# A spline graph convolution: pieces of the first layer taken ahead of the base blocks, sums in column groups, ramp hats

## What was changed

The first piece pairs, seven of them and always all seven, are now computed before the base blocks, with hats made for 56 tiles at once. One piece is added to PSUM in each turn of the base loop, and the gather stage as a block of its own is gone. The 25 rows of a tile's sums now go to one of four groups of 32 output columns (tile number modulo four); ScalarE copies each group out, to the columns of its tiles, with zeros for the others, and the weights are held four times, at rows 0, 32, 64 and 96. The weighting takes the weights as the stationary operand and the sums as the moving one, so the rows come out turned, both blocks of a pair in one bank, and a transpose turns them back. The hats of the first and the last layer are made by clamping to the knots and subtracting neighbours; in the last layer the coordinates are kept in units of the knots. The rounds past the seventh, which this input does not have, keep a loop of their own.

```diff
-            first_layer(nc, sb, ps, sem, held, locals())
-            gather_overflow(nc, sb, ps, sem, (*node_sems, 1), held, iota, blocks, over, rounds, ov_lo, ov_hi, inv_degree, bt1, hid)
+            first_layer(nc, sb, ps, sem, held, locals(), (*node_sems, 1))
...
+def ramps(ch, parts, knee, up):
+    v, ts = ch.eng, slice(parts[0][0].start, parts[-1][0].stop)
+    for to, at, _ in parts:
+        ch.did(v.tensor_scalar(knee[:, to, :, 1], at, 1.0, None, ALU.min))
+        ch.did(v.tensor_scalar(knee[:, to, :, 2], at, 1.0, 2.0, ALU.max, ALU.min))
+        ch.did(v.tensor_scalar(knee[:, to, :, 3], at, 2.0, 3.0, ALU.max, ALU.min))
+        t = ch.did(v.tensor_scalar(knee[:, to, :, 4], at, 3.0, None, ALU.max))
+    ch.need(t)
+    t = ch.did(v.scalar_tensor_tensor(out=up[:, ts], in0=knee[:, ts, :, 0:KS], scalar=1.0, in1=knee[:, ts, :, 1:KS + 1],
+                                      op0=ALU.add, op1=ALU.subtract))
+    ch.need(t)
+    for to, _, taken in parts:
+        t = ch.did(v.scalar_tensor_tensor(out=up[:, to, 0, :], in0=taken.unsqueeze(2).to_broadcast([P, to.stop - to.start, KS]), scalar=1.0,
+                                          in1=up[:, to, 0, :], op0=ALU.min, op1=ALU.mult))
+    return t
...
+    ALWAYS = 7
+    OB = 2 * ALWAYS
+    BATCH = OB // 2 * OT
+    CG = 4
+    KK = KS * KS
...
+        sum_ps = ps("sum_ps", [P, 2, 512], F32, c)
+        row_ps = ps("row_ps", [P, 512], F32, c)
+        turned_bank = ps("turned_ps1", [P, 512], F32, c)
+        add_ps = ps("add_ps1", [P, 4 * 512], F32, c)
+        mini_ps = turned_bank[:, 2 * P:2 * P + OB * OT]
...
-            sp.dma_start(wt1[:, :], g["w1"].rearrange("(a b) i f -> a (b i f)", b=KS)).then_inc(w_in, 16)
+            sp.dma_start(rec[:, BASE:BASE + OB * OT, :], s[:, BASE:BASE + OB * OT, :]).then_inc(rec_o_in, 16)
+            sp.wait_ge(block_ready, 1)
+            for q in range(CG):
+                sp.dma_start(wt1[q * Q:q * Q + KK, :], g["w1"].rearrange("(a b) i f -> a (b i f)", b=KS)).then_inc(w_in, 16)
...
-            nc.vector.memset(blocks[:, :, :], 0.0)
-            nc.vector.memset(no_x[:, :], 0.0)
-            nc.vector.memset(over[:, :, :], 0.0).then_inc(const_done, 1)
-            nc.vector.memset(ovn[:, :], 0.0)
...
+            nc.vector.memset(wt1[:, :], 0.0)
+            ch.need(ch.did(nc.vector.memset(of_block[:, :], 0.0)))
+            dve.sem_inc(block_ready, 1)
+            nc.vector.memset(knee[:, :, :, 0], 0.0)
+            ch.did(nc.vector.memset(knee[:, :, :, KS], float(KS - 1)))
...
+            def make(ch, c0, at, tiles):
+
+                e = bass.ds(at, tiles)
                 dve.wait_ge(hat2_ready, c0 + 1)
-                t = hats(ch, rec[:, e, A0:A0 + D], [P, count * tiles, D, KS], g["hat_consts"], up, down, hat, rec[:, e, ROW])
+                t = ramps(ch, [(slice(0, tiles), rec[:, e, A0:A0 + D], rec[:, e, ROW])], knee, hat)
                 ch.need(t)
...
+            def spread_piece(ch, b, v, done):
+
+                b = bass.ds(b, 1)
+                nc.vector.tensor_tensor(hot[:, v, :], iota[:, :], g["ov_lo"][:, b].to_broadcast([P, P]), ALU.is_equal)
+                t = ch.did(nc.vector.tensor_tensor(hi[:, v, :], iota[:, 0:NT], g["ov_hi"][:, b].to_broadcast([P, NT]), ALU.is_equal))
+                ch.need(t)
+                nc.vector.tensor_tensor(spread[:, v], over[:, b, :].to_broadcast([P, NT, F]),
+                                        hi[:, v, :].unsqueeze(2).to_broadcast([P, NT, F]), ALU.mult).then_inc(done, 1)
...
+            dve.wait_ge(rec_o_in, 16)
+            for m in range(2):
+                make(ch, m * (OB // 2), BASE + m * BATCH, BATCH)
+                for i in range(OB // 2):
+                    n = m * (OB // 2) + i
+                    cross(n, n % 2, i, OT)
+                    if n == 2:
+                        dve.wait_ge(mini_ready, 1)
+                        name_pieces(ch, slice(0, OB), OB, 0)
+            dve.wait_ge(turned_copied, ALWAYS + 1)
+            spread_piece(ch, OB - 2, 0, s_spread)
+            spread_piece(ch, OB - 1, 1, s_spread_last)
+            start, per = ch.n, HATS + 1
             with dve.Fori(0, PAIRS) as it:
                 ch.turn(start, it, per)
-                make(it, it * 2, it * (2 * TPB), 2, TPB)
+                dve.wait_ge(rec_in, (it + 1) * 16)
+                make(ch, base_c(it, 0), it * (2 * TPB), 2 * TPB)
                 for u in range(2):
-                    cross(it * 2 + u, u, u, TPB)
+                    cross(base_c(it, u), u, u, TPB)
+                dve.wait_ge(s_added, it + 1)
+                spread_piece(ch, it, 0, s_spread)
             ch.close(start, PAIRS, per)
...
+            dve.wait_ge(turned_copied, ALWAYS + PAIRS + 2)
+            dve.wait_ge(s_added_all, 1)
+            dve.wait_ge(small_in, 16 * 9)
+            node_done(ch, add_ps[:, 0:NT * F].rearrange("p (t f) -> p t f", f=F))
...
+            for n in range(OB):
+                spread(n // (OB // 2), n, n % 2, n % (OB // 2), OT, of_mini, NM)
             with pool.Fori(0, PAIRS) as it:
                 for u in range(2):
-                    spread(it, it * 2 + u, u, u, TPB, of_block, NQ)
-            spread(PAIRS, PAIRS * 2, 0, 0, TPB, of_block, NQ)
+                    spread(it + 2, base_c(it, u), u, u, TPB, of_block, NQ)
+            spread(PAIRS + 2, base_c(PAIRS, 0), 0, 0, TPB, of_block, NQ)
 
...
-                    h, jj = divmod(j, tiles // 2)
-                    last = nc.tensor.matmul(sum_ps[0:KS * KS, v, h, jj * n:(jj + 1) * n], hat01[:, v, j, :],
+                    jj, q = divmod(j, CG)
+                    last = nc.tensor.matmul(sum_ps[q * Q:q * Q + KK, v, jj * n:(jj + 1) * n], hat01[:, v, j, :],
                                             hat2[:, v, j * n:(j + 1) * n], start=True, stop=True)
                 last.then_inc(sum_ready, 1)
 
-            def weigh(c, v):
+            def weigh(c, w, of, us):
 
                 hold(pe, sums_copied, c + 3, held["pe"])
-                hold(pe, row_copied, c + 1, held["pe"])
                 for k in range(KS):
-                    last = nc.tensor.matmul(row_ps[:, v, 0:FH], sums[:, v, :, k],
-                                            wt1[:, k * FH:(k + 1) * FH], start=(k == 0), stop=(k == KS - 1))
+                    for u in us:
+                        last = nc.tensor.matmul(row_ps[u * F:(u + 1) * F, 0:P], wt1[:, k * F:(k + 1) * F], of[:, u, k, :],
+                                                start=(k == 0), stop=(k == KS - 1))
                 last.then_inc(row_ready, 1)
 
+            def turn(w, us):
+
+                hold(pe, rows_copied, w + 1, held["pe"])
+                hold(pe, turned_copied, w + 1, held["pe"])
+                k = slice(0, len(us) * F)
+                nc.tensor.transpose(turned_bank[:, k], rows_t[k, :], ident[k, k]).then_inc(turned, 1)
+
+            def add_piece(n, some, first, done):
+
+                if some[0] == banks[0]:
+                    hold(pe, s_spread if done is s_added else s_spread_last, n + 1, held["pe"])
+                v = 0 if done is s_added else 1
+                for b0, b1 in some:
+                    last = nc.tensor.matmul(add_ps[:, b0 * F:b1 * F], hot[:, v, :],
+                                            spread[:, v, b0:b1, :].rearrange("p t f -> p (t f)"), start=first, stop=done is s_added_all)
+                if some[-1] == banks[-1]:
+                    last.then_inc(done, 1)
+
+            def name_pieces(at, many):
+
+                nc.tensor.matmul(mini_ps[:, 0:many * OT], first_of[:, :], rec[:, at, ROW], start=True, stop=True).then_inc(mini_ready, 1)
+
+            both = (0, 1)
+            add(0, 0, OT, NM)
+            add(1, 1, OT, NM)
+            pe.wait_ge(block_ready, 2)
+            name_pieces(slice(BASE, BASE + OB * OT), OB)
+            for w in range(ALWAYS):
+                if w + 1 < ALWAYS:
+                    add(2 * w + 2, 0, OT, NM)
+                weigh(2 * w + 1, w, sums_o, both)
+                if w + 1 < ALWAYS:
+                    add(2 * w + 3, 1, OT, NM)
+                if w == 0:
+                    hold(pe, mini_taken, 1, held["pe"])
+                turn(w, both)
+            add_piece(0, banks, True, s_added)
             with pe.Fori(0, PAIRS) as it:
-                for u in range(2):
-                    add(it * 2 + u, u, TPB, NQ)
-                for u in range(2):
-                    weigh(it * 2 + u, u)
-            add(PAIRS * 2, 0, TPB, NQ)
-            weigh(PAIRS * 2, 0)
+                for u in both:
+                    add(base_c(it, u), u, TPB, NQ)
+                add_piece(it + 1, banks[0:2], False, s_added)
+                weigh(base_c(it, 1), it + ALWAYS, sums, both)
+                add_piece(it + 1, banks[2:], False, s_added)
+                turn(it + ALWAYS, both)
+            add(base_c(PAIRS, 0), 0, TPB, NQ)
+            weigh(base_c(PAIRS, 0), PAIRS + ALWAYS, sums, (0,))
+            turn(PAIRS + ALWAYS, (0,))
...
```

(152 more changed lines are left out.)

194 lines of the change are left out of this document (51 added, 143 removed).

## The program it belongs to

```python
def spline_basis(pseudo):                      # D = 3, KS = 5, S = 8
    pos = pseudo * (KS - 1)
    i0 = jnp.clip(jnp.floor(pos), 0, KS - 2).astype(jnp.int32)
    frac = pos - i0
    basis = jnp.prod(jnp.where(combos[None] == 1, frac[:, None, :], 1.0 - frac[:, None, :]), axis=-1)
    idx = jnp.sum((i0[:, None, :] + combos[None]) * strides[None, None, :], axis=-1)
    return (basis, idx)

def spline_conv(x, row, col, basis, idx, W, b):
    z = jnp.einsum('ni,kio->nko', x, W).reshape(N * K, Fout)
    msg = jnp.einsum('es,eso->eo', basis, z[col[:, None] * K + idx])
    out = jax.ops.segment_sum(msg, row, num_segments=N)
    deg = jax.ops.segment_sum(jnp.ones_like(msg[:, 0]), row, num_segments=N)
    return out / jnp.maximum(deg, 1.0)[:, None] + b

h = jax.nn.elu(spline_conv(jnp.ones((N, 1)), row, col, basis, idx, stn1_w, stn1_b))   # first layer, 64 wide
h = jax.nn.elu(spline_conv(h, row, col, basis, idx, stn2_w, stn2_b))                  # second layer, 64 wide
h = jax.nn.elu(h @ stn3_w + stn3_b)
t = h @ stn4_w + stn4_b
basis2, idx2 = spline_basis(jnp.clip(pseudo + t[col] - t[row], 0.0, 1.0))
out = layernorm(x + spline_conv(x, row, col, basis2, idx2, conv_w, conv_b))           # last layer, 32 wide
```

## Where the time went without the edit

| what | value |
|---|---|
| median of three runs | 3414.33 us (3410.61 to 3415.72) |
| the profiled execution | 3409.05 us, its span 3407.3 us |
| mean granted TensorE clock | 0.794 |
| edge placement | 0 to 1179 us |
| first layer, base loop (first hats 1191.9, last `blocks` copy 1334.1) | 1179 to 1334 us |
| first layer, seven pairs of pieces (last `over_rows` copy 1404.5) | 1334 to 1405 us |
| gather stage, 14 additions, one every 2.80 us from 1417.4 to 1445.4 | 1405 to 1458 us |
| node stage and store | 1458 to 1474 us |
| second layer | 1474 to 2767 us |
| small layers and last layer | 2767 to 3407 us |
| busy in the base loop (155 us): TensorE, VectorE, GpSimd | 125.9, 124.7, 55.3 us |
| one piece pair: VectorE hats, GpSimd spread, ScalarE `sums` copies | 2.1, 2.7, 1.6 us |
| last layer, five hat operations of a pair | 3003.76 to 3008.24 us |

### One profiled run, no edit

One profiled execution on the slowest core, in us unless ns is written; L12 is line 12 of the kernel. 1 busy time (PEld: TensorE's weight loads), 2 busy tenths in 40 slices (PEclk: granted clock), 3 DMA queues, 4 the chain that ended last, 5 costly groups with the idle time before them and its releaser, 6 DMA issues. The chain is left out here.

```text
span 3407.3 us, 72341 instructions
## 1 busy us (share of the span) xinstructions
PE 2161.5 (63%) x24783; PEld 1805.5 (53%) x24783; DVE 1592.7 (47%) x4323; ACT 1420.8 (42%) x2524; POOL 2156.6 (63%) x2135
## 2 busy tenths in 40 slices
PE   3363453554543089837777777777777757888886
PEld 2353443443533088615555555555655536777775
DVE  9863443444443186532222322223223237777775
ACT  6242332322322011024554564555545625666654
POOL 0077777777777632156777777777777615777772
PEclk9976666666665556768999999999989968999998
DMA  2000000000000010021112221222122112222221
GB/s 90 1 3 3 3 3 3 3 3 3 3 3 3 13 34 0 0 61 43 51 46 53 51 52 46 52 50 52 45 52 52 47 13 27 28 28 28 28 28 20
DMA packets 217990, 95.75 MB, mean 28 GB/s; under 512 B 195283, under 2 KB 198638, under 8 KB 217578
## 3 DMA queue, kind: packets, MB, share of 16 engines
q0 software_dynamic: 63904, 47.85, 7.6%
q1 hardware_dynamic: 153666, 42.88, 5.6%
q10 hardware_dynamic: 260, 2.56, 0.2%
HBM read 68.52 MB, written 25.00 MB: 27 GB/s over the span
## 5 line engine op out<-in xcount | busy, mean ns | idle before, releaser
L540 POOL DMA_INDIRECT slots<-record,slot_i x784 | 761.5, 971 | 403.9 <-issue 246.9
L1486 POOL DMA_INDIRECT feattwo<-table,index x800 | 807.6, 1010 | 257.6 <-issue 237.5
L1376 PE MATMUL agg_pstwo<-aparttwo,basistwo 128*125 128x256 f32 x1600 | 450.5, 436 | 230.7 <-ACT aparttwo L1286 149.8
L1376 PEld LDWEIGHTS agg_pstwo<-aparttwo,basistwo 128*125 128x125 f32 x1600 | 333.3, 217 | 343.8 <-issue 287.8
L410 PE MATMUL row_bc<-ident,col_row 128*128 128x128 f32 x791 | 158.5, 363 | 448.5 <-ACT col_lo_b L382 447.0
L1738 POOL DMA_INDIRECT t_far<-t_nodes,t_index x296 | 361.1, 1220 | 90.2 <-issue 90.2
L410 PEld LDWEIGHTS row_bc<-ident,col_row 128*128 128x128 f32 x791 | 132.1, 197 | 453.7 <-issue 453.5
L1169 DVE TENSOR_TENSOR basistwo<-hat01two,uptwo 128x500 f32<-128x500 f32 x200 | 133.9, 680 | 475.7 <-PE agg_pstwo L1376 472.2
L1286 ACT COPY aparttwo<-feattwo 32x256 f32<-32x256 f32 x800 | 321.0, 401 | 9.5
L1394 PEld LDWEIGHTS rows_pstwo<-aggtwo,wttwo 125*64 125x64 f32 x9728 | 287.9, 138 | 60.3 <-issue 60.3
L1394 PE MATMUL rows_pstwo<-aggtwo,wttwo 125*64 125x64 f32 x9728 | 292.0, 222 | 41.9 <-ACT aggtwo L1292 26.4
(11 more groups left out here) (312 smaller groups left out, 3740.2 us busy)
## 6 DMA issues: line engine op xcount, KB each, us to landing
feattwo<-table,index POOLq DMA_INDIRECT x800, 2.4
x_slots<-x_part SPq DMA_DIRECT2D x25, 512.0 KB, 2.7
apart<-x_slots SPq DMA_DIRECT2D x400, 32.0 KB
slots<-record,slot_i POOLq DMA_INDIRECT x784, 2.1
slots<-zeros SPq DMA_DIRECT2D x1, 5544.0 KB, 22.5
t_far<-t_nodes,t_index POOLq DMA_INDIRECT x296
apart_o<-x_slots SPq DMA_DIRECT2D x208, 8.0 KB
rec<-slots SPq DMA_DIRECT2D x12, 224.0 KB, 2.5
```

The lines of the kernel that those rows point to most:

```text
L540: pool.indirect_dma_start(slots, bass.IndirectOffsetOnAxis(ap=slot_i[:, u, j:j + 1], axis=0), record[:, u, j, :], None).then_inc(sent[u], 16)
L1376: last = nc.tensor.matmul(agg_ps[:K, at, j * NQ * F:(j + 1) * NQ * F], basis[:, i % 2, j, :], apart[:, i % 2, j].rearrange("p q f -> p (q ...
L1486: pool.indirect_dma_start(feat[:, h.feat, j, :], None, table, bass.IndirectOffsetOnAxis(ap=index[:, h.feat, j:j + 1], axis=0)).then_inc(ca ...
```

## Forecast, written ahead of the run

The prediction took TensorE to bound the first layer. From 3414 us it subtracted 101 in the first layer and 15 in the last, giving 3298 us, with 3260 to 3342 holding it eight times in ten.

## Timing with the edit

The edit saved 3.1% of the run time.

The changed kernel took 3307.49 us (median of four, 3300.90 to 3312.84) against 3412.47 us for the kernel before (four runs beside it): ratio 0.9691, 95% interval 0.9671 to 0.9711, so 105 us less. The two profiled executions differ a little less than the medians: the span is 3306.2 us, 101.1 less than the span before.

What follows compares the result with a forecast made beforehand.

Steps and rivals of the forecast that it cites:

- TensorE bounds the work in the base loop: First layer before the change: TensorE bounds the work, busy 19.4 of 20 us at half the granted clock.
- The average of 11.4 us a pair: Base loop before the change: the average period of a pair, against which the new 10 us was set.
- an addition of up to 5 us: Base loop: each pair takes on one addition, 2.8 us at 0.89 of the clock and up to 5 at half.
- The new period, 10 us with 10 for TensorE and 8.5 for VectorE: Base loop: TensorE needs 5 + 2 + 3 us, 10 with the turn, VectorE 8.5; the period is 10 us.
- One addition in each turn, and the turn no longer than before: Base loop: each pair takes on one addition, yet its period is 10 us against an average of 11.4.
- The weighting at 1.5 to 2.5 us: First layer: a pair's 20 new weighting records take 1.5 to 2.5 us, against 4.7 us before.
- contiguous weights that load faster than 128 strided columns: First layer's weighting: contiguous weights for 128 contiguous columns replace 128 strided columns for 64; 235 ns a record before.
- Column groups that "may let the small aggregations overlap": First layer: column groups may let small aggregations overlap on TensorE; a base pair's 128 records took 5.6 us before.
- Piece pairs at 5 us, all done by 1228: Pieces ahead of the base loop: about 5 us a pair, since each engine holds 3 to 4; 1189 to 1228.
- The end of the layer, 9 us: First layer after the base loop: last block, turn and addition run from 1348 to 1357, against 1458 before.
- The last layer, 15 us: Last layer: hats fall from 4.6 to about 2.8 us per pair; 15 of a possible 23 us are counted.

## Review

### Why the prediction was right, and which of its steps were not

The forecast was 3298 us, 101 us less in the first layer and 15 in the last; 3307.5 us was measured. Direction and size were right; the bound it began with was not, and its terms for the first layer missed both ways.

**Main cause.** The measured 105 us come from VectorE work that became shorter, from additions that moved beside it, and from TensorE work that overlaps in column groups. With the first layer's hats put back to their old form alone, the kernel took 3347.5 us, 40 slower, the base period rising from 9.17 to 12.5 us. With the twelve additions taken out of the base loop and done after it, it took 3335.9 us, 28 slower. With the last layer's hats put back it took 3325.5 us, 18 slower. With the weighting's two operands swapped back, so that the two blocks of a pair no longer overlap, it took 3323.2 us, 16 slower. These are losses when one part is undone, and do not add up to shares: the shorter hats are what makes the turn with an addition shorter than the old one without. By stages, the pieces went from 71 us behind the base loop to 49 ahead of it (from about 10 us a pair to 6.5), and the 53 us of additions behind them are gone, but for a longer end of the layer.

**"TensorE bounds the work in the base loop": wrong.** TensorE was busy 97% of the time at half clock, which was read as the bound of the loop before. All twelve turns took 10.58 us, at a clock of 0.50 as at 0.67, and that is VectorE's hats, for which GpSimd waited 6.75 us a turn, and GpSimd's 3.83 us behind them. The average of 11.4 us a pair that the prediction used was a miscount: it counted the half pair at the end as half a turn. TensorE mattered as the next limit: its 10.3 us of records at half clock left no room for an addition of up to 5 us. Whether the old weighting and aggregation with an addition in each turn would have bound the loop was not run.

**The new period, 10 us with 10 for TensorE and 8.5 for VectorE: mis-sized, and the wrong engine.** It was 9.17 us, and VectorE sets it (99.5 of 110 us busy; TensorE 81.1). The order of the two engines was the wrong way round because 128 aggregation records fell to 1.4 us, not 5, and the clock was 0.87 and not half. VectorE needed 9.04 instead of 8.5, its one-hot compare alone taking 1.35 us beside GpSimd's spread where it takes 0.29 with GpSimd idle. Over twelve turns the loop took 10 us less than forecast. That the period came out near 10 is in part luck: it is another engine's.

**One addition in each turn, and the turn no longer than before: right.** Done after the loop the additions cost 28 us, and the loop was only 0.9 us a turn shorter without them, in part because the granted clock then fell from 0.87 to 0.53.

**The weighting at 1.5 to 2.5 us: the size was met, the reason was wrong.** It took 2.4 us at half clock, and 1.31 at full clock, a little under the range. The prediction counted on contiguous weights that load faster than 128 strided columns. With the sums as stationary operand in contiguous columns a record still cost 225 ns at half clock (235 before), so it is not the stride. Nor does a single block's weighting cost less with the weights stationary: for the last block, which stands alone, it took 2.37 us at half clock (in the kernel with the additions after the loop) against 2.45 before, and 1.28 us at full clock where both blocks of a pair take 1.31. The two blocks of a pair write to two halves of the output partitions, and their matmuls overlap. The prediction looked for such an overlap in the aggregations only; that its price for the weighting fitted was luck.

**Column groups that "may let the small aggregations overlap": they do, and in the base loop it is worth nothing.** With neighbouring tiles in the same group, 64 records took 1.58 instead of 0.71 us and the kernel 3307.3 us, the same. The Trainium skill, "TensorEngine Tiling (Array Packing)", section Theoretical Speedup, gives up to 4 times for a dimension of at most 32; the trace shows 2.2 times for these matmuls of 25 stationary and 20 moving columns. In the pieces a pair's aggregation fell from 4.1 to 1.5 us at half clock; no run took that away, so its worth is open.

**Piece pairs at 5 us, all done by 1228: too short by 13 us.** They took 6.5 us each and the base hats began at 1241 us, although the first hats came at 1185 and not at 1189. No engine is full (TensorE 31, ScalarE 26 of 52 us): a pair's weighting at half clock (2.4 us) and ScalarE's four groups of copies (1.7 us for the sums of each block, 0.3 for the rows and 0.3 for the turned rows) stand one behind the other, 6.4 of the 6.5 us. The prediction took each engine's own load for the period of a loop that alternates between them. Seven pairs make 10 us of the excess; the rest is the first pair's filling and the 4.3 us in which VectorE prepares the first additions.

**The end of the layer, 9 us: too short by 13.** From the last turn of the loop to the node stage it took 22.1 us. TensorE sat 5.5 us in front of the last addition, where the program has loops with nothing to do for this input; with them left out the gap was 0 and the kernel took 3302.0 us. The last addition ran for 5.1 us at a lower clock, where one in the loop took 3.3, and the rest is the last single block in series.

**The last layer, 15 us: 17.8.** Five hat operations of 4.5 us (the prediction took 4.6) became seven of 2.4 us in all, and TensorE's waits for the basis fell from 61.7 to 51.0 us.

Together: 13 us too long in the pieces, 10 too short in the loop and 13 too long at the end make the 16 us by which the first layer missed its forecast (84.8 less against 101). With 1.6 us more in the second layer and 17.8 less in the last, the stretches make 101.0 of the 101.1 us in the span.

### What to carry to other kernels

An engine that is busy 97% of a loop need not set its period: look whether the period follows that engine's clock, and which engine's waits add up to the period exactly. Work moved beside a loop is free only up to the slack of the engine that then bounds it, so cut that engine's work (here the hats) in the same step; and a faster engine that waits behind another gives nothing, as the order of the column groups in the base loop. An operation that became cheaper has its reason only when its price is also read where it stands alone. Where engines hand work round within a turn, forecast the turn by the chain of hand-overs, not by the largest load, and count the empty loops and the last serial block.

### What the runs showed of the hardware

**VectorE beside GpSimd.** The same compare (one-hot, 128 by 128) of the changed kernel, once with GpSimd idle and once while its spread ran:

```profile
1257.92 0.29 DVE L755 TENSOR_TENSOR ov_hot<-iota,ov_lo 128x128 f32<-128x128 f32 x1 [1.83 <-PE add_ps L890]
```

```profile
1299.47 3.83 POOL L832 TENSOR_TENSOR hat<-hat,of_block 128x640 f32<-128x640 f32 x2 [5.21 <-DVEq L722]
...
1302.10 1.35 DVE L755 TENSOR_TENSOR ov_hot<-iota,ov_lo 128x128 f32<-128x128 f32 x1
```

GpSimd ends at 1303.30 and the compare 0.15 us later. It pays 1.06 us more, and the products pay about as much: two take 2.96 us in each turn, where the last block's single one, begun 0.2 us before GpSimd's instruction, took 0.99. A cast in the pieces took 1.25 us too, and ended with GpSimd's spreads at 1194.4 us:

```profile
1190.42 4.00 POOL L832 TENSOR_TENSOR hat<-hat,of_mini 128x640 f32<-128x640 f32 x3
...
1193.20 1.25 DVE L742 CAST ovn_i<-ovn 128x14 int32<-128x14 f32 x1
```

By the Trainium skill, "GPSIMD Engine Reference", section Specifications, GpSimd shares its SBUF interfaces with VectorE and collides with VectorE instructions that have two SBUF inputs or run in a two-port mode. The compare and the products have two, so the traces agree; which mode the cast ran in no run here shows.

**The clock.** The granted clock has two levels here, 0.50 (1.2 GHz) and 1.00 (2.4 GHz), and a value between them is the mean of a stretch. With an addition (six matmul records of 512 columns and two of 64) in each turn the base loop stood at 0.91 from 1260 to 1280 us, TensorE busy 15.3 of 20 us. With the additions taken out the loop stood at 0.53, TensorE busy 58.5 of 110 us. The loop before, with TensorE busy 19.4 of 20 us, stood at 0.50, and at 0.67 in its second half. That activity releases the throttle is what the Trainium skill says ("TensorE: Matmul & The Clock Gate", section "Part 1: The HAM clock gate"); of these three loops, the one with the additions is the one with the higher clock. What the clock is worth shows in the weighting of a pair: 2.40 us at 0.50 and 1.31 at 1.00.

**Two halves of the output partitions.** At either level, ten weighting records of one block took as long as twenty of two blocks that alternate between partitions 0 to 63 and 64 to 127: 2.37 and 2.40 us at 0.50, 1.28 and 1.31 us at 1.00.
